# Second expert stage of a two-layer transformer kernel: routing work re-placed, copies moved to ScalarE, three scatters in flight

**Profile.** The page is one execution under the profiler, slowest core; times in us unless marked ns, Lnnn a source line. Parts: engine busy times, 40 slices in busy tenths (PEclk is TensorE's granted clock), DMA queues, the critical chain, the costliest instruction groups (busy, mean ns, idle before and its releaser), DMA issues. The chain is left out here.

```text
span 1456.3 us, 20848 instructions
## 1 busy us (share of the span) xinstructions
PE 1083.1 (74%) x7039; PEld 643.7 (44%) x7039; DVE 843.3 (58%) x2172; ACT 528.6 (36%) x832; POOL 474.2 (33%) x468
## 2 busy tenths in 40 slices
PE   5761149914898999999999989887679716685684
PEld 4661136702243344444454434325558615573343
DVE  4767810043867787878777887832774304372354
ACT  1330013403165556555666546455212101120122
POOL 3110054055126002620154114343451471407362
PEclk8975568965599899999999999998989957898797
DMA  3213013323303111311222234313345423321021
GB/s 101 88 58 111 1 37 105 93 43 91 82 14 95 36 36 48 95 35 36 59 92 66 70 86 128 124 45 129 114 141 161 137 62 98 105 82 52 20 56 53
DMA packets 111908, 112.19 MB, mean 77 GB/s; under 512 B 17445, under 2 KB 95013, under 8 KB 108773
## 3 DMA queue, kind: packets, MB, share of 16 engines
q1 hardware_dynamic: 74054, 72.00, 17.3%
q0 software_dynamic: 12048, 25.71, 6.3%
q10 hardware_dynamic: 25704, 13.18, 3.3%
HBM read 65.22 MB, written 41.94 MB: 74 GB/s over the span
## 5 line engine op out<-in xcount | busy, mean ns | idle before, releaser
L2119 DVE TENSOR_REDUCE maxima<-psum 128x1 f32<-128x512 f32 (+4 forms) x624 | 390.7, 644 | 122.5 <-PE psum L1938 66.4
L2056 ACT ACTIVATE probs<-psum 128x1024 f32<-128x1024 f32 (+3 forms) x384 | 300.5, 809 | 290.1 <-PE psum L1953 214.9
L1933 PE MATMUL psum<-ka,qa 75*128 75x512 bf16 (+3 forms) x528 | 169.3, 353 | 26.3 <-DVE maxima L2119 14.2
L114 POOL DMA_INDIRECT f_got<-expert_out,dense x128 | 127.8, 998 | 170.0 <-issue 74.2
L1966 PE MATMUL psum<-probs,v_wide 128*32 128x512 f32 (+3 forms) x1536 | 169.9, 515 | 0.0
L2362 PE MATMUL psum<-w_gu,g_xT 128*128 x384 | 107.6, 428 | 74.5 <-issue 52.1
L2451 ACT ACTIVATE g_silu<-psum 128x512 f32<-128x512 f32 x80 | 47.7, 597 | 298.6 <-PE psum L2362 128.2
L1949 PE MATMUL psum<-qa,ka 78*128 78x512 bf16 (+3 forms) x528 | 145.1, 338 | 5.2 <-ACT probs L2056 4.3
L1426 POOL DMA_INDIRECT sorted<-x_rows,to_row x76 | 74.8, 984 | 213.1 <-ACT probs L2056 112.1
L1362 POOL DMA_INDIRECT w_gu<-expert_out,to_row x64 | 65.4, 1021 | 163.0 <-ACT probs L2056 103.2
L2362 PEld LDWEIGHTS psum<-w_gu,g_xT 128*128 128x128 f32 x384 | 76.6, 210 | 94.4 <-issue 84.0
(11 more groups left out here) (326 smaller groups left out, 1722.8 us busy)
## 6 DMA issues: line engine op xcount, KB each, us to landing
g_rows<-sorted SPq DMA_DIRECT2D x192, 64.0 KB
expert_out<-g_y ACTq DMA_DIRECT2D x48, 256.0 KB
qa<-q_steps SPq DMA_DIRECT2D x30, 192.0 KB
ka<-k_steps SPq DMA_DIRECT2D x10, 576.0 KB
w<-in_W SPq DMA_DIRECT2D x16, 256.0 KB
w_gu<-in_gu SPq DMA_DIRECT2D x4, 1024.0 KB
sorted<-blank SPq DMA_DIRECT2D x64, 64.0 KB
q_steps<-w_gu SPq DMA_DIRECT2D x12, 256.0 KB
```

The costliest lines, as they stand in the source:

```text
L114: self.pool.indirect_dma_start(oob_is_err=False, **transfer).then_inc(self.landed[u], 16)
L1933: mm = pe.matmul(bank[:, h * width:(h + 1) * width], qa[b][0:ROWS_MAX, h0 + h, qt * P:(qt + 1) * P], ka[b][0:ROWS_MAX, h0 + h, seg * HALF: ...
L2056: act.activation(probs[k % PRING][:, 2 * pair:2 * pair + 2, 0:w], PS[:, 2 * pair:2 * pair + 2, 0:w], ACT.Exp).then_inc(exps, 1)
L2119: dve.tensor_reduce(maxima[:, seg, h0:h0 + heads, qt], bank[:, 0:heads * width].rearrange("p (h k) -> p h k", h=heads), AX.X, ALU.max).the ...
```

**Old kernel.**

- median of 3 runs: 1465.81 us (1463.92 to 1467.65)
- the profiled execution: 1458.05 us, span 1456.3 us
- granted TensorE clock, mean of the span: 0.857
- TensorE matmul busy: 1083.1 us (74%)
- VectorE busy: 843.3 us (58%)
- ScalarE busy: 528.6 us (36%)
- GpSimd busy: 474.2 us (33%)
- DMA: 112.19 MB, mean 77 GB/s

**Computes.**

```python
logits = flat @ router_w.T + router_bias            # flat: 4096 x 128, 32 experts
scores = softmax(logits)
topk_scores, topk_idx = top_k(scores, 4)
topk_scores = topk_scores / clip(topk_scores.sum(-1), 1e-12)
h = silu(einsum('nd,ehd->neh', flat, gate_w)) * einsum('nd,ehd->neh', flat, up_w)
expert_out = einsum('neh,edh->ned', h, down_w)
out = (take(expert_out, topk_idx) * topk_scores).sum(1)
out = out + silu(flat @ sgate_w.T) * (flat @ sup_w.T) @ sdown_w.T
x = layernorm(x + out)
```

**Patch.** Dense rows of batches 0 and 1 are made at the end of the last batch's attention, behind part 0's tile table; batches 2 and 3 follow behind part 1's table as before. The copies of the transposed products (hT) move from VectorE to ScalarE, which also issues a group's store ahead of its silu. The last batch's chain gets a second PSUM bank for every second transpose and projection, begins its norm on GpSimd after 5 scatters instead of 8, and its logits come one group later, its count at group 8 instead of 3, its table at group 15 instead of 8. VectorE takes up to 10 steps of the queue in a group up to group 15 (12 before), and one after that. The spaced scatters have three in flight instead of two. The load of the shared expert's weights moves from group 6 to group 26, and the sums of gathered rows move to earlier places.

```diff
@@ -98,7 +98,7 @@
         engine.wait_ge(sem, count)
 
 
-AHEAD, AHEAD1 = 4, 2
+AHEAD, AHEAD1 = 4, 3
 
 
 class Spaced:
@@ -1154,6 +1154,14 @@
 
 
 FIRST_UNITS, FIRST_BANKS = 6, 4
+
+
+def in_second_bank(unit):
+
+    kind, b, c = unit
+    return b == BATCH - 1 and c == 1 and kind in ("turn_att", "proj", "turn_new")
+
+
 SECOND_MOMENTS_AT = 26
 
 
@@ -1208,8 +1216,11 @@
 
     def bank_of(self, unit):
 
+        kind, b, c = unit
         n = SIDE_NO[unit]
-        return self.G.bank[n % FIRST_BANKS] if n < FIRST_UNITS else self.bank
+        if n < FIRST_UNITS:
+            return self.G.bank[n % FIRST_BANKS]
+        return self.G.bank[6] if in_second_bank(unit) else self.bank
 
     def read_past(self, engine, unit):
 
@@ -1236,7 +1247,9 @@
     kind, b, c = unit
     G, bank = S.G, S.bank_of(unit)
     no = SIDE_NO[unit]
-    if no >= FIRST_UNITS:
+    if in_second_bank(unit):
+        pe.wait_ge(S.side_read, no - 1)
+    elif no >= FIRST_UNITS:
         pe.wait_ge(S.side_read, no)
     elif no >= FIRST_BANKS:
         pe.wait_ge(S.side_read, no - FIRST_BANKS + 1)
@@ -1258,7 +1271,7 @@
         for t in half:
             mm = pe.transpose(bank[:, (t % 4) * P:(t % 4 + 1) * P], S.att[b % 2][:, t].rearrange("p g e -> p (g e)"), G.ident[:])
     elif kind == "proj":
-        S.read_past(pe, ("turn_att", b, c))
+        S.read_past(pe, ("turn_att", b, 1) if b == BATCH - 1 else ("turn_att", b, c))
         for t in half:
             mm = pe.matmul(bank[:, (t % 4) * C:(t % 4 + 1) * C], S.attT[:, t * P:(t + 1) * P], S.w_o[:],
                            start=(t % 4 == 0), stop=True, skip_group_check=True)
@@ -1291,9 +1304,11 @@
     elif kind == "turn_new":
         if b:
             act.wait_ge(S.xT_kept, b * 16)
-        act.activation(S.xT[:, half], S.bank, ACT.Copy).then_inc(S.side_read, 1)
+        act.activation(S.xT[:, half], S.bank_of(unit), ACT.Copy).then_inc(S.side_read, 1)
     elif kind == "turn_att":
-        act.activation(S.attT[:, half], S.bank, ACT.Copy).then_inc(S.side_read, 1)
+        if b == BATCH - 1:
+            act.wait_ge(S.dense_done, 2)
+        act.activation(S.attT[:, half], S.bank_of(unit), ACT.Copy).then_inc(S.side_read, 1)
     elif kind == "q":
         if b:
             act.wait_ge(Q.part_done[0], b * 3)
@@ -1457,7 +1472,7 @@
 def emit_side_vector(dve, S, Q, unit):
 
     kind, b, c = unit
-    bank = S.bank
+    bank = S.bank_of(unit)
     S.written(dve, unit)
     if kind == "v":
         rows = Q.v_rows[b % 2]
@@ -2159,6 +2174,8 @@
                             queue.add(part_tiles(dve, S, order, 0))
                         if b == 2:
                             queue.add(tile_table(dve, S, order, 0))
+                            for early in range(2):
+                                queue.add(dense_rows(dve, S, order, early))
 
                 def over(b, r):
                     f = FINISH[b]
@@ -2227,12 +2244,12 @@
 PART_GROUPS = PART_TILES // FT
 GROUPS = 2 * PART_GROUPS
 LEFT = K1 * TB - FINISH[LAST - 1].paced
-COUNT_AT, TABLE_AT = 3, 8
+COUNT_AT, TABLE_AT = 8, 15
 CLEAR_FROM, CLEARS = 13, 3
 GOT_RING, AHEAD_GOT = 3, 4
-SUMS_BESIDE_GROUPS = {34: (0, 0), 36: (0, 1), 39: (1, 0), 41: (1, 1), 44: (2, 0), 46: (2, 1)}
-SUMS_BESIDE_CHUNKS = {(0, 1): (3, 0), (0, 3): (3, 1), (3, 1): (4, 0), (3, 3): (4, 1),
-                      (5, 1): (5, 0), (5, 3): (5, 1), (7, 1): (6, 0), (7, 3): (6, 1)}
+SUMS_BESIDE_GROUPS = {31: (0, 0), 34: (0, 1), 36: (1, 0), 39: (1, 1), 42: (2, 0), 44: (2, 1), 47: (3, 0)}
+SUMS_BESIDE_CHUNKS = {(0, 1): (3, 1), (2, 0): (4, 0), (2, 3): (4, 1),
+                      (3, 3): (5, 0), (4, 2): (5, 1), (5, 1): (6, 0), (6, 1): (6, 1), (7, 0): (7, 0)}
 POWERS = ((0, 3), (3, 5), (5, 7), (7, 8))
 POWERS_BEHIND = {5: (0,), 6: (1,), 7: (2, 3)}
 SCALED_BESIDE = {(6, 0): 0, (6, 1): 1, (6, 2): 2, (7, 2): 3, (7, 3): 4}
@@ -2304,7 +2321,7 @@
                 sp.wait_ge(G.cleared, 16)
                 sp.wait_ge(table_read, 1)
                 for n in range(GROUPS):
-                    if n == RING + 2:
+                    if n == PART_GROUPS + 2:
                         for dst, name in ((F.w_g, "sg"), (F.w_u, "su"), (F.w_d, "sd")):
                             sp.dma_start(dst[:], I[name]).then_inc(F.loaded, 16)
                         sp.dma_start(F.xT_all[:], G.xT_dram[:, 0:LAST * SEQ]).then_inc(F.xT_here, 16)
@@ -2409,7 +2426,7 @@
                     if n % 2 == 0:
                         load_experts(n)
                     emit_group(n)
-                    if n == 1:
+                    if n == 2:
                         emit_chain("turn_new", 0)
                         emit_chain("turn_new", 1)
                     if n:
@@ -2457,6 +2474,11 @@
                     act.dma_start(G.expert_out1[part][m * FT * P:(m + 1) * FT * P, :].rearrange("(t p) c -> p t c", p=P),
                                   y[n % RING][:]).then_inc(kept[n % RING], 16)
 
+                def copy_hT(n):
+                    act.wait_ge(hT_psum, n + 1)
+                    wait_past(act, y_psum, n - 1)
+                    act.activation(hT[n % 2][:], HT_BANK, ACT.Copy).then_inc(hT_done, 1)
+
                 def emit_normed(i):
                     act.wait_ge(shift_done, 1 + [a <= i < b for a, b in POWERS].index(True))
                     for j in range(HALF_TILES):
@@ -2468,23 +2490,27 @@
                     emit_side_scalar(act, S, None, ("turn_att", LAST, c))
                 copy_xT(0)
                 for n in range(GROUPS):
+                    if n >= 3:
+                        store(n - 3)
                     emit_silu(n)
-                    if n == 1:
+                    if n == 2:
                         for c in range(2):
                             emit_side_scalar(act, S, None, ("turn_new", LAST, c))
+                    if n:
+                        copy_hT(n - 1)
                     if n + 1 < GROUPS:
                         copy_xT(n + 1)
-                    if n == 0:
+                    if n == 1:
                         emit_scale(act, S, 1, LAST, x_last, 0, TB)
-                    if n == 1:
+                    if n == 2:
                         emit_exp1(act, S, LAST)
-                    if n >= 3:
-                        store(n - 3)
+                copy_hT(GROUPS - 1)
+                store(GROUPS - 3)
                 for i in range(HALVES):
                     for c in range(HC1):
                         emit_silu(chunk_unit(i, c))
-                        if i == 0 and c < 3:
-                            store(GROUPS - 3 + c)
+                        if i == 0 and c < 2:
+                            store(GROUPS - 2 + c)
                         if (i, c) in SCALED_BESIDE:
                             emit_normed(SCALED_BESIDE[i, c])
                 for i in range(len(SCALED_BESIDE), HALVES):
@@ -2505,11 +2531,6 @@
                     dve.wait_ge(silu_done, n + 1)
                     wait_past(dve, hT_psum, n - 1)
                     dve.tensor_tensor(split(h[n % 2]), gate_up(n)[1], split(silu[n % 2]), ALU.mult).then_inc(h_done, 1)
-
-                def emit_hT(n):
-                    dve.wait_ge(hT_psum, n + 1)
-                    wait_past(dve, y_psum, n - 1)
-                    dve.tensor_copy(hT[n % 2][:], HT_BANK).then_inc(hT_done, 1)
 
                 def emit_chunk(i, c):
                     m = chunk_unit(i, c)
@@ -2557,15 +2578,14 @@
                 queue.add(measure(dve, S, steps, 1, LAST, x_last))
                 queue.drain()
                 for n in range(GROUPS):
-                    if n:
-                        emit_hT(n - 1)
-                        queue.advance(4)
+                    pace = 5 if n <= TABLE_AT else 1
                     emit_h(n)
-                    queue.advance(4)
+                    queue.advance(pace)
                     if n >= 2:
                         emit_y(n - 2)
-                        queue.advance(4)
-                    if n == 1:
+                    if n < TABLE_AT:
+                        queue.advance(pace)
+                    if n == 2:
                         emit_side_vector(dve, S, None, ("logits", LAST, 0))
                         queue.add(soften(dve, S, steps, LAST))
                         queue.drain()
@@ -2573,18 +2593,17 @@
                     if n == COUNT_AT:
                         queue.drain()
                         queue.add(place(dve, S, steps, LAST))
+                        queue.add(part_tiles(dve, S, steps, 1))
                         queue.add(pick(dve, S, steps, LAST))
-                        queue.add(part_tiles(dve, S, steps, 1))
                         queue.add(tile_table(dve, S, steps, 1))
                     if n == TABLE_AT:
                         queue.drain()
                         read_table(1)
-                        for b in range(BATCH):
+                        for b in range(2, BATCH):
                             queue.add(dense_rows(dve, S, steps, b))
                     if n in SUMS_BESIDE_GROUPS:
```

(6 more changed lines are left out.)

**Forecast.** The second part's first load, waiting for all scatters, was taken to limit the gain. Second part about 14 us earlier, 1 us charged for the shared weights' load: 1465.8 - 13 = 1453 us, range 1434 to 1470.

**Outcome.** Run time went up by 1.0%.

The kernel became slower: 1477.16 us median (1464.18 to 1485.9) against 1461.72 (1455.13 to 1467.65) for the kernel before in the same runs, a ratio of 1.0101 (95% interval 1.007 to 1.0131). The profiled execution took 1482.35 us.

A forecast was written before the change was run, and what follows sets the result against it.

The forecast's parts named there:

- Three in flight should bring them to about 1.4 us each and take them off the path: Second expert stage: the last batch's 32 scatters, 1.83 us each before, would speed up and stop delaying the second part.
- I had said 1108: Last batch's scatters: started some 8 us later at the old rate, they would end at about 1108 us.
- The rival: First part: scatters as dense as gathers stop other engines; half of 68 us lost, less the gain, about 1486 us; slower 0.19.
- About half of the 31 us back: Second expert stage, first 24 groups: of 127.55 us, some 31 above 96 are lost; about half would return, as routing stays.
- the 14 that I put into the sum: Second expert stage: the second part would start about 14 us earlier than 1131.70 us.
- my 1118 us: Forecast start of the second part, its first group of tiles being the 25th; 1131.70 us before.
- What limits the gain is the second part's first load, which waits for all scatters: Start of the second part: its first load waits for the last batch's 32 scatters, out from 1042.87 to 1099.61 us before.
- None of this lowers TensorE's own floor of 4 us: Groups of the second expert stage: an undisturbed group would still take about 4 us on TensorE.
- What follows is shifted, not shortened: After the second part starts: gathers, 32 in 40 us with TensorE working 7.77 us, are kept, so no time is gained.
- The shared weights' load was charged with 1 us: Gathers' stretch: the shared weights' load now falls among the gathers and costs 1 us.

**Why the prediction was wrong.**

The forecast was 1453 us, 13 below; the kernel took 1477.16 us, 1.0% more than the kernel before beside it (1461.72 us). The main cause is one constant: three scatters in flight instead of two. The changed kernel with two in flight again took 1442.1 us, 35 us less, and the kernel before with three in flight and nothing else changed took 1501.14 against 1465.72 us, 35 us more. Everything else in the change together is worth a gain of 1.8% (ratio 0.982, interval 0.9732 to 0.9908). In the profiled executions 10 us of this gain lie in the second expert stage; the other 6 us lie ahead of its first group, whose start also differed by 7 us between the changed kernel with three and with two in flight (1005.18 and 998.18), although their code is the same up to the stage's first scatter.

- **"Three in flight should bring them to about 1.4 us each and take them off the path" is the step that failed.** The pace was right: the last batch's scatters went out 1.31 us apart instead of 1.83. But the sum had no term for what they do to the engines beside them when GpSimd leaves only 0.30 us between two. Two groups took 40.41 us beside the last batch's scatters and two took 24.66 us beside the earlier ones; with two in flight the same pairs took 7.48 and 12.08 us, 45 us less. ScalarE stood 5 us, VectorE 27.49 us and TensorE 15.29 us at a time, with inputs that were ready or that stood in another engine's delayed queue. There was also little to win: at the old pace, with two in flight in the changed kernel, the scatters ended at 1106.6 us (I had said 1108) and cost a wait of 7.76 us.
- **The rival was named, and its chance was set too low.** I wrote that the scatters could become as dense as GpSimd's gathers of the experts' results and stop the other engines, for about 1486 us, and gave slower 0.19. The profile before had the evidence: gathers with four in flight left 0.30 us between them and TensorE worked 7.77 of 40 us, while scatters with two in flight left 0.78 us on the mean and groups ran undisturbed at 4.00 us. The same operation of the same engine was on both sides, and the change moved the scatters to the gathers' pace. Its price, half of the scatters' 68 us, was near the 35 us that were measured.
- **"About half of the 31 us back" held only in part once the third scatter was away.** Of the 127.55 us that the 24 groups of the first part took before, 31 lay above 4 us per group. With two in flight they took 116.5 us from the first group to the 25th (998.18 to 1114.72): 11 us less, instead of the 14 that I put into the sum. That the second part began near my 1118 us is partly luck, as the first group had begun 6 us earlier. Besides the 7.76 us of wait for the scatters, some 10 us were lost in groups 17 to 22, where rows were loaded too late: SyncE's rounds of loads and clears took 5.3 to 5.8 us there.
- **"What limits the gain is the second part's first load, which waits for all scatters" is half right.** It limits the kernel with two in flight, by 7.76 us, and a slower pace still more: with a fill on GpSimd between the scatters, 2.3 us apart, group 24 began 30 us after group 23 and the kernel took 1462.01 us. In the changed kernel itself the last scatter left at 1110.11 and group 24 came only at 1152.83, so nothing was left to win there by quicker scatters. The later count does not decide either: with two in flight the kernel took 1442.1 us with the count at group 8 and 1445.16 at group 3, the same within the intervals; the early count has a wait of its own, 7.69 us of TensorE for the choice of experts.
- **"None of this lowers TensorE's own floor of 4 us" was wrong, in the change's favour.** Undisturbed groups took 3.74 us instead of 4.00. With the hT copy on ScalarE the product on VectorE is ready sooner, and the 0.24 us that TensorE mostly waited for it in each group is gone.
- **"What follows is shifted, not shortened" held.** From the first gather of results to the end it took 310.3 us before and 308.9 after; the loss of the profiled execution, 24.3 us, was complete at the first gather (141.8 us from the first group to it before, 166.5 after, 133.6 with two in flight).
- **The shared weights' load was charged with 1 us and seems to cost more.** It fell not among the gathers, as I had said, but 18 us before the first of them. Right behind its issue at 1151.9 a group step took 10.89 us (1156.57 to 1167.46), with 5.85 us of wait for loaded rows; with two in flight such a step took 7.50 us. Against 3.74 us that is 4 to 7 us. No run took this load away, so this is a reading of the trace and not an isolated cost.

**What to carry to other kernels.**

Before raising the number of indirect transfers in flight, look in the profile at a stretch where the same engine already issues them back to back, and read what the other engines do beside it: here GpSimd's transfers at 1.28 us left TensorE 19 to 30% of its time, and at 1.83 us they left it nearly all. A queue that finishes sooner is worth no more than the wait that it ends, here 7.76 us. One constant that costs 35 us hid a gain of 1 to 3% in the rest of the change; constants that change the pace of an engine should be timed alone.

**What the runs showed of the hardware.**

The sharpness of the effect was not expected. The DMA engines were busy 30% of the stalled 40 us, and 58% of an undisturbed stretch of the kernel before (1080 to 1120 us) in which TensorE worked for 37.50 of 40 us, so their mean load is not what stops the others; and between 1.83 us (no stalls of this kind) and 1.28 us (20 us per group) lies a gap of about half a microsecond on GpSimd. With a fill of 0.54 us and its wait between scatters, 2.3 us apart, there were no such stalls either. It is not only the DMA queues that stand: VectorE and ScalarE began work 5 to 27 us after they were free and all their inputs were there, and SyncE needed 9.12 us for an issue that took 1.96 once the scatters had ended.

The Trainium skill, page "SBUF — State Buffer", section "SBUF: two separate sides", describes the reverse case: VectorE in a two-port mode keeps GpSimd from writing its descriptors, and transfers issued from ScalarE's or SyncE's queue are not touched. The traces here do not agree with that as the cause: GpSimd kept its pace of 1.28 us, and it was VectorE, ScalarE, TensorE and SyncE's issue that stood. What it is in these transfers that holds the others was not found, and whether the gap or the number in flight sets it is open. The engines' instructions also come over DMA queues (the profile lists two of the kind "instruction", with 57 and 45 packets in the changed kernel); that they came late is a rival that no run tests. Three in flight with a gap of a few tenths of a microsecond was not tried, nor a smaller number of gathers in flight.
